# Gates' chain on PSUM operands, and an order planned with another table of durations, in a fused cross-attention and gated-attention kernel

## The diff under test

The last logits of each half stay in their PSUM bank. A new item `gs` adds the SBUF sum of the earlier ones to them there and subtracts the maxima, `ge` (ScalarE) takes the exponential in place, and `gm` works on that bank, so that no VectorE instruction of these items reads two SBUF tensors; the bank is given back by the last instruction of `gm`. The minimum of the two halves of maxima (`mc`) becomes a reduction over one SBUF operand. The scheduler takes its durations, lags and DMA landings from one table, and adds a cost for entering and leaving tiled matmuls; the numbers in `AT` stay, with a new entry `held` of 0.

```diff
-AT = (dict(p=[2.5, 15.14, 35.81, 48.12], over=7.63, mx0=-7.37, ...
+AT = (dict(p=[2.5, 15.14, 35.81, 48.12], over=7.63, held=0, mx0=-7.37, ...
...
-                    self.add(("ga", h), "dve", 0.2, b + 1.2, [("gt", h), ("gm", 2 * (h // HALVES - 1) + h % 2)])
+                    if h // 2 % NG < NG - 1:
+                        self.add(("ga", h), "dve", b + 1.2, [("gt", h)])
+                    else:
+                        part = 2 * (h // HALVES) + h % 2
+                        self.add(("gs", part), "dve", b + 1.2, [("gt", h)])
+                        self.add(("ge", part), "act", b + 1.3, [("gs", part)])
+                        self.add(("gm", part), "dve", b + 1.4, [("ge", part), ("ope", TT * j - 1)])
...
-        if ph.ffn:
-            for half in range(2):
-                self.add(("gm", 2 * j + half), "dve", 4, b0 + (2 if half else -4), [("ga", HALVES * (j + 1) - 2 + half), ("ope", TT * j - 1)])
...
-    LAG = {"pe": 0.2, "act": 0.17, "dve": 0.15, "pool": 0.15, "sp": 2.5}
-    LANDING = {"cz": 4, "wr": 7, "ws": 9, ... "vl": 4, "sd": 3}
-    TILING = {"PV": "columns", "sm": "columns", "mx": "rows"}
+    TILED = {"PV": "columns", "sm": "columns", "mx": "rows"}
+    TAKES = {"pe": {"S": (0.456, 0.66), "S/f": (0.228, 0.43), "PV": (1, 1.25), "mx": (0.662, 0.77), "mx/f": (0.435, 0.545), "sm": (1.009, 1.13),
...
+             "dve": {"ev": (2.06, 2.15), "ga": (0.15, 0.23), "hsl": (0.6, 0.69), "lb": (1.96, 2.04), "ln": (3, 3.08), "mc": (0.15, 0.25), "ml": (0.2, 0.28),
...
+    ISSUE, SIGNAL, REFILL, ENTER, LEAVE = 0.62, 0.09, 0.107, 0.09, 0.11
+    SHARED = ("hsl", "fl")
+
+    def takes(self, it):
+
+        engine = self.work[it][0]
+        table, kind = self.TAKES[engine], it[0]
+        busy, seen = table.get(kind + "/f" * stage(batch(it)).ffn) or table[kind]
+        return (busy * self.ISSUE, busy * self.ISSUE + seen) if engine == "sp" else (busy, seen + self.SIGNAL * (engine != "pe"))
...
+                        mode = self.TILED.get(it[0])
+                        if mode is None:
+                            begin += max(self.LEAVE * (tiled is not None), self.REFILL * (free[name] < now))
+                        elif tiled is None:
+                            begin += self.ENTER
+                        elif mode == tiled == "columns":
+                            begin -= 0.14
+                        tiled = mode
+                    elif it[0] in self.SHARED:
+                        begin = max(now, free["pool"])
...
-                        dve.tensor_tensor(nm[:, 0, 0:G * TT], nm[:, 0, 0:G * TT], nm[:, 1, 0:G * TT], ALU.min).then_inc(maxima_ok, 1)
+                        if g:
+
+                            wait_emptied(dve, ("mt", g - 1))
+                        dve.tensor_reduce(least[:, 0:G * TT], nm[:, :, 0:G * TT].rearrange("p h t -> p t h"), axis=AX.X, op=ALU.min).then_inc(maxima_ok, 1)
...
-                        lg, eg = glog[:, part % 2], gexp[:]
...
+                    elif kind == "gs":
+                        h = last_gates(it[1])
+                        lg = full(("gt", h))[:, 0:TT // 2 * GC].rearrange("p (t c) -> p t c", c=GC)
+
+                        wait_emptied(dve, ("gt", h - 2))
+                        link(dve.tensor_tensor(lg, lg, glog[:, h % 2], ALU.add))
...
-                        dve.tensor_tensor(g1[:, 2], kept, g1[:, 0], ALU.mult)
-                        dve.tensor_tensor(g1[:, 3], eg[:, :, SH], g1[:, 1], ALU.mult)
-                        link(dve.tensor_tensor(share, eg[:, :, SH + 1], g1[:, 1], ALU.mult))
-
-                        dve.scalar_tensor_tensor(g1[:, 4], share, tg2[:, 1:2], g1[:, 2], ALU.mult, ALU.mult)
-                        link(dve.tensor_tensor(both, share, g1[:, 3], ALU.add))
-                        link(dve.scalar_tensor_tensor(both, both, tg2[:, 0:1], g1[:, 3], ALU.mult, ALU.mult))
-                        link(dve.tensor_tensor(sc[:, first:first + TT // 2], both, g1[:, 4], ALU.add))
+                        dve.tensor_tensor(gsum[:, 0], eg[:, :, SH], g1[:, 1], ALU.mult)
+                        dve.tensor_tensor(gsum[:, 1], eg[:, :, SH + 1], g1[:, 1], ALU.mult)
+                        link(dve.tensor_tensor(kept, kept, g1[:, 0], ALU.mult))
+                        dve.tensor_reduce(both, share, axis=AX.X, op=ALU.add)
+                        link(dve.scalar_tensor_tensor(kept, kept, tg2[:, 1:2], gsum[:, 1], ALU.mult, ALU.mult))
+                        link(dve.scalar_tensor_tensor(g1[:, 2], both, tg2[:, 0:1], gsum[:, 0], ALU.mult, ALU.mult))
+                        dve.tensor_tensor(sc[:, first:first + TT // 2], kept, g1[:, 2], ALU.add).then_inc(emptied["dve"], 1)
```

More of the change, by code:

```diff
@@ L105, in copied @@
         return g // 2 + 1 if e < PHASES[0].G else (g - NG * B) // 2 + 1
-AT = (dict(p=[2.5, 15.14, 35.81, 48.12], over=7.63, mx0=-7.37, mxn=12.3, ctx=[18.4, 40.15, 13.68], load=[19.73, 48.58], norm=[28.97, 50.99], turned=[27.96, 23.9], vp=[38.13, 3], out=[1.5, 1.69], xr=-21.46, split=38.75, off={"ad": -0.59, "ln": 0.31, "pka": -0.33, "pkl": -1.14, "s2": 5.61, "gt": -1.09, "sma": -2.26, "trl": 2.36, "l2": 0.99, "mx": 0.07, "tra": 0.09, "mxr": -0.9}),
-      dict(p=[0.69, 18.6, 36, 50], over=6.09, mx0=-5.5, mxn=12.04, load=[51.51, 62.62], norm=[43.61, 30.7], turned=[30.5, 37.03], vp=[39, 3], out=[-1.13, 3.73], xr=-13.34, off={"trl": -0.94, "ad": -2.39, "tra": 1.65, "l2": 2.38, "cp": -4.87, "hsl": 0.44, "ev": -0.54, "ln": -0.9, "hs": -1.11, "sma": -1.35, "pqa": 1.36, "pkl": 0.75, "s3": 0.52, "pka": -0.28, "ssa": -0.53}))
+AT = (dict(p=[2.5, 15.14, 35.81, 48.12], over=7.63, held=0, mx0=-7.37, mxn=12.3, ctx=[18.4, 40.15, 13.68], load=[19.73, 48.58], norm=[28.97, 50.99], turned=[27.96, 23.9], vp=[38.13, 3], out=[1.5, 1.69], xr=-21.46, split=38.75, off={"ad": -0.59, "ln": 0.31, "pka": -0.33, "pkl": -1.14, "s2": 5.61, "gt": -1.09, "sma": -2.26, "trl": 2.36, "l2": 0.99, "mx": 0.07, "tra": 0.09, "mxr": -0.9}),
+      dict(p=[0.69, 18.6, 36, 50], over=6.09, held=0, mx0=-5.5, mxn=12.04, load=[51.51, 62.62], norm=[43.61, 30.7], turned=[30.5, 37.03], vp=[39, 3], out=[-1.13, 3.73], xr=-13.34, off={"trl": -0.94, "ad": -2.39, "tra": 1.65, "l2": 2.38, "cp": -4.87, "hsl": 0.44, "ev": -0.54, "ln": -0.9, "hs": -1.11, "sma": -1.35, "pqa": 1.36, "pkl": 0.75, "s3": 0.52, "pka": -0.28, "ssa": -0.53}))
 PHASES = Phase(False), Phase(True)
@@ L149, in __init__, with add @@
         self.items, self.banks = self.run()
-    def add(self, item, engine, time, step, after=()):
+    def add(self, item, engine, step, after=()):
         assert item not in self.work, item
-        self.work[item] = (engine, time, after)
+        self.work[item] = (engine, after)
         self.step[item] = step + stage(batch(item)).AT["off"].get(item[0], 0)
@@ L161, in weights @@
             begun = ("pq", 0, 0, 0) if w == 2 else None
[L162 to L165, removed]
+            self.add(("wr", w), "sp", at, [("wlo", w - 1), begun])
+            self.add(("wh", w), "act", at, [("wr", w), ("ws", w - 2)])
+            self.add(("wlo", w), "dve", at, [("wh", w), ("wlo", w - 1)])
+            self.add(("ws", w), "sp", at, [("wlo", w)])
         for c in range(4 * NG):
             j, at = c // NG, c // NG * TURN + PHASES[0].AT["split"] + 3 * (c % NG)
[L168 to L175, removed]
+            self.add(("fr", c), "sp", at, [("fl", c - 2), ("tr", j + 1, 1, NG - 1)])
+            self.add(("fh", c), "act", at, [("fr", c), ("fs", c - 1)])
+            self.add(("fl", c), "dve", at, [("fh", c), ("fl", c - 1)])
+            self.add(("fs", c), "sp", at, [("fl", c)])
+        self.add(("ci", 0), "sp", -30)
+        self.add(("ca", 0), "dve", -20, [("ci", 0)])
+        self.add(("ce", 0), "act", -20, [("ca", 0)])
+        self.add(("cd", 0), "dve", -20, [("ce", 0)])
     def change(self):
@@ L181, in change @@
         at = TURN * (B - 1)
-        self.add(("fi", 0), "sp", 2, at + 28, used)
-        self.add(("fb", 0), "dve", 2, at + 28, [("fi", 0), ("cd", 0)])
+        self.add(("fi", 0), "sp", at + 28, used)
+        self.add(("fb", 0), "dve", at + 28, [("fi", 0), ("cd", 0)])
         for i in range(2):
             last = STEPS * (NG * B - 1 + i) - 1
-            self.add(("cz", i), "sp", 0.7, last + 1, [("S", last, PHASES[0].G - 1)])
-            self.add(("co", i), "sp", 2.6, last + 1, [("cz", i)])
+            self.add(("cz", i), "sp", last + 1, [("S", last, PHASES[0].G - 1)])
+            self.add(("co", i), "sp", last + 1, [("cz", i)])
     def attend(self, j):
@@ L220, in attend @@
                 if ph.ffn:
[L221 to L225 removed]
+                    self.add(("gt", h), "pe", b + 1, [("ev", h), ("fb", 0)])
@@ new lines, in attend @@
+                    if h // 2 % NG < NG - 1:
[5 more added lines that the diff above has]
+                        self.add(("gm", part), "dve", b + 1.4, [("ge", part), ("ope", TT * j - 1)])
+                self.add(("hs", h), "act", b + 1, [("ev", h)])
@@ L227, in project @@
+                self.add(("hsl", h), "dve", b + 1.2, [("hs", h), ("gt", h)])
```

(118 more changed lines are left out.)

52 lines of the change are left out of this document (26 added, 26 removed), and 8 rows, old and new, of the table TAKES.

## The program it belongs to

```python
# stage one
x = x + tanh(g_xattn) * (softmax(q @ k.T * SCALE) @ v @ Wo + bo)   # q of layernorm(x), k and v of ctx
# stage two, on y = layernorm(x)
q = (q / norm(q) + query_embedding) * softplus(temperature)
h = softmax(q @ k.T / sqrt(32)) @ v
gates = softmax(h @ Wr.T + br)                # 15 routed heads
mask = one_hot(top_k(gates, 3)).sum(-2)
sw = softmax(h @ Ws.T + bs)                   # 2 shares
total = 2 * sw[0] * sw[0] + (2 * sw[1] * gates * mask * 3).sum()
x = x + tanh(g_ffn) * ((h * total) @ Wp.T + bp)
```

## The kernel as it stood

| what | value |
|---|---|
| time, median of 3 | 5000.62 us (4998.94 to 5014.54) |
| span of the profiled execution | 5005.2 us |
| PE busy | 4571.6 us, 91% |
| PE busy of 600 us, stage one (700 to 1300 us) | 576.84 us |
| PE busy of 600 us, FFN stage (3100 to 3700 us) | 552.24 us |
| DVE busy | 3138.7 us, 63% |
| ACT busy | 2516.0 us, 50% |
| POOL busy | 3389.9 us, 68% |
| granted TensorE clock, 700 to 1300 us and 2500 to 3100 us | 0.97 and 0.95 |

### One profiled run, no edit

The page is one execution under the profiler, slowest core; times in us unless marked ns, Lnnn a source line. Parts: engine busy times, 40 slices in busy tenths (PEclk is TensorE's granted clock), DMA queues, the critical chain, the costliest instruction groups (busy, mean ns, idle before and its releaser), DMA issues.

```text
span 5005.2 us, 67480 instructions
## 1 busy us (share of the span) xinstructions
PE 4571.6 (91%) x21568; PEld 2352.4 (47%) x21568; DVE 3138.7 (63%) x3955; ACT 2516.0 (50%) x4577; POOL 3389.9 (68%) x2667
## 2 busy tenths in 40 slices
PE   4899999999999999998989989999999899899886
PEld 3455555545454545454444544544444445444333
DVE  4554545454545454576767777776767677777764
ACT  3343434353434343445656656556556566465453
POOL 1665656565656565566777778777778687777766
PEclk8999999999999999999999999999999999999988
DMA  7466565756555656554344344353434353443432
GB/s 227 123 175 176 154 189 154 202 154 179 143 166 145 174 144 164 145 141 133 96 120 125 98 128 131 87 148 112 131 104 121 102 142 91 126 123 96 126 87 72
DMA packets 516174, 682.50 MB, mean 136 GB/s; under 512 B 42609, under 2 KB 371825, under 8 KB 506609
## 3 DMA queue, kind: packets, MB, share of 16 engines
q1 hardware_dynamic: 515824, 678.18, 48.9%
HBM read 323.83 MB, written 150.99 MB: 95 GB/s over the span
## 4 chain that ended last, share of the span: by engine, by line
PE 73%; DVE 10%; DMA 7%; issue 4%; ACT 4%; SPq 2%; POOL 1%; ACTq 0%; DVEq 0%; POOLq 0%
PE aux L903 25%; PE aux L995 19%; PE aux L1009 17%; PE aux L977 6%; DVE nm L1333 3%; PE aux L1021 3%; DVE h_raw L1353 2%; DMA xs<-x_after_xattn 2%; ACT probs L1193 1%; SPq L792 1%; DMA xs<-in_x 1%; DMA x_after_xattn<-xs 1%; PE aux L947 1%; DMA raw<-in_ctxT 1%; PE aux L1029 1%
## 5 line engine op out<-in xcount | busy, mean ns | idle before, releaser
L882 POOL TENSOR_TENSOR added<-added,probs 128x512 f32<-128x512 f32 x1433 | 1828.5, 1307 | 904.2 <-PE aux L1009 517.3
L1333 DVE TENSOR_REDUCE nm<-aux 128x2 f32<-128x1024 f32 x1536 | 1809.9, 1220 | 908.4 <-PE aux L977 907.5
L1193 ACT ACTIVATE probs<-aux 128x512 f32<-128x512 f32 x2151 | 1186.5, 599 | 1086.8 <-PE aux L995 1047.3
L995 PE MATMUL aux<-stack 128*128 128x512 f32 x4096 | 1430.0, 441 | 145.9 <-ACT probs L1193 61.6
L995 PEld LDWEIGHTS aux<-stack 128*128 128x128 f32 x4096 | 721.3, 193 | 1003.3 <-issue 340.4
L1009 PE MATMUL aux<-probs,v 128*32 128x512 f32 (+1 forms) x4302 | 985.2, 628 | 2.4 <-ACT probs L1193 1.3
L882 POOL TENSOR_TENSOR added_f<-added_f,probs 128x512 f32<-128x512 f32 x537 | 679.5, 1301 | 124.3 <-PE aux L1009 104.3
L977 PE MATMUL aux<-ck_hi,cq_hi 32*128 32x512 f32 (+1 forms) x3072 | 466.8, 499 | 167.9 <-DVE nm L1333 133.9
L903 PE MATMUL aux<-xT_hi,wqk 128*128 128x512 f32 x1536 | 584.1, 424 | 3.7 <-ACT v_out L1163 1.6
L977 PEld LDWEIGHTS aux<-ck_hi,cq_hi 32*128 32x128 f32 (+1 forms) x3072 | 183.8, 191 | 631.9 <-issue 607.3
L903 PE MATMUL aux<-wvo,parts 128*128 128x512 f32 x1536 | 406.6, 402 | 13.4 <-issue 9.6
(11 more groups left out here) (128 smaller groups left out, 4535.1 us busy)
## 6 DMA issues: line engine op xcount, KB each, us to landing
wqk<-w_split SPq DMA_DIRECT2D x256, 256.0 KB, 3.8
wvo<-w_split SPq DMA_DIRECT2D x64, 1024.0 KB, 7.2
parts<-h_kept SPq DMA_DIRECT2D x128, 512.0 KB, 4.2
stack<-cq_hi SPq DMA_DIRECT2D x128, 256.0 KB, 6.0
stack<-ck_hi SPq DMA_DIRECT2D x128, 256.0 KB, 6.4
v_kept<-v_out SPq DMA_DIRECT2D x128, 256.0 KB, 2.5
v<-v_kept SPq DMA_DIRECT2D x64, 512.0 KB, 6.1
h_kept<-h_hi SPq DMA_DIRECT2D x128, 256.0 KB, 2.4
```

The source lines that it names most:

```text
L882: pool.tensor_tensor(onto, onto, exp_buffer(T, e), ALU.add).then_inc(added_ok, 1)
L995: ins = pe.matmul(out, stack[:, g % 2, e * ph.SLOTS + ks, jt * P:(jt + 1) * P], stack[:, g % 2, e * ph.SLOTS + qs, n * HALF:(n + 1) * HALF ...
L1193: act.activation(exp_buffer(T, e), aux[:, o.bank["S", T, e], :], ACT.Exp, scale=ph.SCALE).then_inc(probs_ok, 1)
L1333: dve.tensor_reduce(nm[:, half, first:first + 2 * TT - t:TT], aux[:, b:b + 2, :], axis=AX.X, op=ALU.max, negate=True).then_inc(emptied["dv ...
```

## Forecast, written ahead of the run

TensorE was taken to set the end, with its waiting, chiefly for VectorE to empty score maxima, to be won. Sum: 5000 - 50 (gates) - 10 (other waits) + 10 (new order) = 4950 us, between 4880 and 5030 us.

## On the chip

The kernel now needs 2.9% less time.

| what | before | after |
|---|---|---|
| time, median of 4 runs each | 5007.58 us | 4862.44 us (4840.23 to 4888.63) |
| ratio | 1 | 0.9712, 95% interval 0.9681 to 0.9743 |
| span of the profiled execution | 5005.2 us | 4886.8 us |
| DVE busy | 3138.7 us | 3069.3 us |
| granted clock, 700 to 1300 us and 2500 to 3100 us | 0.97 and 0.95 | 1.00 and 0.96 |

What follows compares the result with a forecast made beforehand.

Steps and rivals of the forecast that it cites:

- 50 us for the gates: FFN stage, TensorE's path: one observed wait of 3.1 us behind the gates' chain, times 16, won: 50 us.
- 10 us for other waits: TensorE: less clock loss and fewer other waits, one of 11.6 us for h_raw, may give 10 us more.
- 10 us against for the new order: Both stages: order planned anew with other durations but the same offsets, so both shuffle; 10 us against the change.
- The way to the other side that the forecast named: FFN stage: more TensorE waits for banks and maxima, about 72 us, ending near 5022 us; slower by over 0.3%: 0.25.
- the 5 us less that the forecast had: Gates' chain on VectorE: with PSUM operands roughly 5 us less per copy, 80 us of VectorE time over 16 copies.
- the forecast's fear of it: PSUM: a gate's bank is now held until its gates are done, while maxima take four of eight banks.

## Looking back

### Why the prediction was wrong: the order was taken for a small cost

The change put the gates' chain on PSUM operands and planned the whole order anew from another table of durations. The forecast was 4950 us, 4880 to 5030, from 50 us for the gates, 10 us for other waits and 10 us against for the new order. The kernel took 4862.44 us, 145 us less than before. That it would be faster was right.

**The main cause is in two about equal parts, and the forecast had one.** With the old operands put back in the new order the kernel took 4935.53 us; with the old planner and the new operands it took 4931.14 us. The kernel before, measured beside both, took 5003.5 us. Each part alone thus wins about 70 us of the 145. The planner's part lies in stage one. The operands' part lies in the FFN stage: in the same order, from the first to the last addition of the gates' biases (called the marks below), old operands took 2464.5 us and new ones 2383.3 us.

**The step that failed: "both stages shuffle; I put 10 us against the change for this".** Instead of losing 10 us, the new order won 54 us in stage one, of whose waits the forecast took none into its sum (the first mark comes at 2239.1 us instead of 2293.4 us). That stage has no gates; the new order with the old operands reached the mark at 2231.9 us, and the new operands with the old planner only at 2296.0 us, so the gain is the order's. The new engine values (durations, lags, tiling costs, and in the plan, a rule that lets the split of h_raw, the attention output before its projection, begin only when GpSimd is free) bring part of it by themselves: with them and the old DMA values the mark came at 2272.2 us, 24 of the 57 us by which the whole new table beats the old planner. The new DMA values alone made it worse, 2319.1 us; only both together gave 2239.1 us, and 2226.5 us with the engine values 4% off. Which of the engine values does it was not tried.

The trace shows how for one of the waits. The timeline of the kernel before, in one batch of stage one (start, duration, engine, instruction, idle time before it):

```profile
1046.02 1.06 ACT L1086 ACTIVATE kv_hi<-raw 128x1024 fp32r<-128x1024 f32 x1 [4.12 <-DMA raw<-in_ctxT]
...
1046.98 1.07 ACT L1193 ACTIVATE probs<-aux 128x512 f32<-128x512 f32 x2
...
1048.19 1.22 PE L977 MATMUL aux<-ck_hi,cq_hi 64*128 64x512 f32 x4 [3.79 <-ACT probs L1193]
```

In the planned order of ScalarE, a conversion of the context stood ahead of exponentials whose scores were ready. It waited 4.12 us for its load, and TensorE then waited 3.79 us for a bank that the exponentials had to empty. Just before, TensorE had been at the full clock; the windows of the kernel before show both sides of the wait (after the length, busy us of PE, PEld, DVE, ACT and POOL, then the clock):

```profile
1030.00:1046.00 16.00, 14.41 (x66) 6.11 (x64) 11.01 (x13) 7.04 (x13) 10.19 (x8) 1.00 0.65 153
1046.00:1052.00 6.00, 3.81 (x10) 1.33 (x10) 2.54 (x3) 3.15 (x5) 4.84 (x4) 0.54 0.98 274
```

The granted clock fell from 1.00 to 0.54, near the lower level of 1.2 GHz, after the wait. The same place in the kernel after:

```profile
1045.62 1.09 ACT L1237 ACTIVATE probs<-aux 128x512 f32<-128x512 f32 x2 [1.07 <-PE aux L1039]
...
1048.40 1.06 ACT L1130 ACTIVATE kv_hi<-raw 128x1024 fp32r<-128x1024 f32 x1 [1.69 <-DMA raw<-in_ctxT]
...
1049.99 1.65 PE L1039 MATMUL aux<-stack 128*128 128x512 f32 x6 [0.60 <-ACT probs L1237]
```

The new order puts two of these exponentials ahead of the conversion; ScalarE then waits 1.69 us for the load and TensorE 0.60 us. Every batch had this wait and two more: from 700 to 1900 us TensorE waited 18.2, 18.5 and 8.2 us, for exponentials, maxima and an eviction, five times each. The other two were not followed to their causes. After, 6.1 us are left of all, and the clock of 700 to 1900 us rose from 0.97 to 1.00. So waits of 45 us in 1200 us went with a lower clock besides.

**Between the marks of the FFN stage the time hangs on the order, and the width of this was not foreseen either.** With the gates' new instructions, six kernels took 2350.8, 2372.7, 2383.3, 2385.0, 2432.2 and 2504.2 us there, in five orders (the second and third differ in the form of the minimum alone). The kernel after alone spread by 48 us over its four executions, so the second to the fourth are alike, but 153 us from end to end is more than that. Planned with engine values that are 4% off, the kernel as a whole took 4982.35 us, only 0.3% less than before. The way to the other side that the forecast named, more waiting in the FFN stage, was thus real. That the order that was built did not fall into it was not assured by its table, and so in part luck. So the 145 us are not a property of the new table alone.

These six times follow the busy time of one instruction, the subtraction that splits h_raw and reads two SBUF tensors: 84.8, 124.7, 131.4, 136.1, 171.7 and 199.9 us, in the same sequence. The two kernels with old operands do not fit in: 2446.4 us with 73.4 and 2464.5 us with 120.1. That the six go together is seen; that it is the cause was not tried.

**The gates' price was near, but not by the path of the forecast.** The forecast read one 3.12 us wait for maxima behind the gates' chain in 16 copies, 50 us. At the same order, old against new operands made 73 us. Yet TensorE's waits for maxima from 2300 to 4600 us were 54.0 + 18.5 us with the old operands in the new order, and 58.1 + 17.2 us with the new ones, against 86.5 + 11.7 us in the kernel before. So the new order had shortened these waits already, and in it the operands did not. What the slow chain cost there was another wait: with the old operands TensorE waited 44.5 us, in 13 waits, for the bank that the gates' chain held for about 10 us. The kernel before did not hold that bank through the chain. With the old planner the new operands went with waits for maxima of 55.0 + 16.5 us, and the FFN stage between the marks went from 2446.4 to 2385.0 us; as the new items shift that order too, the operands' own share is not separated there. The chain fell from 9.3 to 3.6 us in the copies compared, near the 5 us less that the forecast had. With the short chain TensorE's list of waits has none for that bank, so the forecast's fear of it came true only with the old operands. The minimum, also off its second SBUF operand, has no clear part: with it alone put back the kernel took 4863.99 us, and the two ratios to the kernel before (0.9749 and 0.9712) leave room for a few tenths of a per cent.

The Trainium skill, page "SBUF — State Buffer", section "Who interferes with whom", states that a VectorE instruction with two SBUF inputs contends with a GpSimd instruction that reads SBUF, and that one with at most one SBUF input does not. By that rule, the trace agrees: the same kind of four-element product takes 1241 ns at the median with two SBUF operands, beside a GpSimd that adds, and 152 to 161 ns with one in PSUM, in the same order of work.

**The 10 us for other waits did not come from where they were sought.** The forecast named the wait of 11.6 us for h_raw. It stayed at 11.3 us: the subtraction that splits h_raw, which keeps VectorE from the work that TensorE waits for, was not changed. The chain of work that ended last in the kernel after has it near the end:

```profile
4738.09 35.30 DVE h_raw L1401
```

A window over it (busy us as above) shows GpSimd, the fifth of them, at 34.83 of 35.40 us, in 29 instructions:

```profile
4738.00:4773.40 35.40, 22.86 (x112) 7.49 (x111) 35.40 (x3) 18.20 (x34) 34.83 (x29) 0.92 0.00 1
```

One subtraction, 0.67 us at its least, lasted as long as GpSimd added without a gap, and ended 0.55 us after the last addition. The same page of the Trainium skill, "SBUF — State Buffer", section "SBUF: two separate sides", states that of a GpSimd instruction that reads SBUF and a VectorE instruction with two SBUF inputs, whichever begins first holds the pair of ports for its whole instruction while the other blocks. By that rule, the trace agrees that VectorE was blocked while GpSimd worked; it shows besides that the blocking can outlast one addition of 1.3 us, as here it went on over 29 instructions.

### What to carry to other kernels

A short VectorE chain beside a busy GpSimd does well to keep one operand of each instruction in PSUM, and a bank may be held for it once the chain is short: held by the slow chain it cost 44.5 us of waits. In a planned order an instruction that waits for a load blocks ready work behind it on its engine, and TensorE pays twice, in waiting and in clock. Before one believes that a better planner made a better order, one plans again with values a few per cent off: here stage one kept its gain, and the FFN stage lost 121 us, more than the planner had won.

### What the runs showed of the hardware that was not expected

A VectorE subtraction of 512 columns with two SBUF operands, 0.67 us at its least, lasted 35.3 us in the kernel after and 35.5 us in the kernel before, while GpSimd was busy 34.8 of 35.4 us with additions back to back in both. It did not get a turn between two of them, and ended 0.55 and 0.56 us after the last. Other instructions with two SBUF operands did get turns: in the new order with the old operands, four-element products took 1.24 us at the median, in one copy within seven additions back to back, and the median of the same subtraction is 1.19 us in the kernel after. What decides between the two is open.
